# Expert weights split in six pieces, GpSimd's expert 1 behind VectorE's expert 0, and 12 instead of 50 matmuls of ones

## What was changed

Every split of an expert's weights, VectorE's and GpSimd's, is issued as six casts and six subtractions of 128x512 instead of one and one of 128x3072; the semaphore counts only the last cast. GpSimd waits, before its first expert, until VectorE's expert 0 is done. TensorE runs 12 matmuls of ones instead of 50 behind the shared experts of tile 0.

```diff
+PIECE = WEXP // 6
...
             of_part = [big_r[:, ring_at[i] + at:ring_at[i] + at + WEXP] for i in range(2)]
-            engine.tensor_copy(of_part[BIG], whole).then_inc(big_done, 1)
+            pieces = [slice(o, o + PIECE) for o in range(0, WEXP, PIECE)]
+            for w in pieces:
+                ins = engine.tensor_copy(of_part[BIG][:, w], whole[:, w])
+            ins.then_inc(big_done, 1)
             engine.wait_ge(big_done, n)
-            return engine.tensor_tensor(of_part[SMALL], whole, of_part[BIG].bitcast(F32), ALU.subtract)
+            for w in pieces:
+                ins = engine.tensor_tensor(of_part[SMALL][:, w], whole[:, w], of_part[BIG][:, w].bitcast(F32), ALU.subtract)
+            return ins
...
             pool.wait_ge(mid_in, 16 * 3 * (RING - EARLY))
+            pool.wait_ge(e0_parts, 1)
             for e in range(1, E):
...
             shared(0)
-            keep_clock(50)
+            keep_clock(12)
```

## What the kernel has to compute

```python
def _expert(xf, w1, w3, w2):
    return jax.nn.silu(xf @ w1) * (xf @ w3) @ w2
...
x = x + attention(_layernorm(x), ctx, mask, Wq, Wk, Wv, Wo, ...)     # 2 x 1024 rows of 512
xf = _layernorm(x).reshape(T, D)
logits = xf @ router_w + router_b
topk_vals, topk_idx = jax.lax.top_k(logits, 2)
...                                                                  # sparse: -inf but at the two
gates = jax.nn.softmax(sparse, axis=-1)
routed = jax.vmap(_expert, in_axes=(None, 0, 0, 0))(xf, routed_w1, routed_w3, routed_w2)
x = x + jnp.einsum('etd,te->td', routed, gates) + shared experts(xf)
```

## The kernel as it stood

| what | value |
|---|---|
| median of 3 runs | 854.63 us (849.05 to 855.35) |
| the profiled execution | 851.08 us, its span 849.3 us |
| TensorE (PE) busy | 773.2 us, 91% |
| VectorE (DVE) busy | 516.8 us, 61% |
| GpSimd (POOL) busy | 275.4 us, 32% |
| ScalarE (ACT) busy | 243.7 us, 29% |
| chain that ended last | PE 75%, DVE 8%, ACT 6%, issue 6% |
| GpSimd's subtractions of weights | 7, 50.5 us, mean 7212 ns |
| matmuls of ones, whole kernel | 176, 47.4 us, mean 426 ns |

### Profiler output for the unedited kernel

One profiled execution on the slowest core, in us unless ns is written; L12 is line 12 of the kernel. 1 busy time (PEld: TensorE's weight loads), 2 busy tenths in 40 slices (PEclk: granted clock), 3 DMA queues, 4 the chain that ended last, 5 costly groups with the idle time before them and its releaser, 6 DMA issues.

```text
span 849.3 us, 15722 instructions
## 1 busy us (share of the span) xinstructions
PE 773.2 (91%) x4370; PEld 606.0 (71%) x4371; DVE 516.8 (61%) x1611; ACT 243.7 (29%) x758; POOL 275.4 (32%) x275
## 2 busy tenths in 40 slices
PE   0789999997899999999998889999999998999996
PEld 0558877774568888887874647777777776888885
DVE  6466677763466566676662684444444448677775
ACT  3034444442025434454341002222222231000000
POOL 5213333332312242233311591951800005232221
PEclk9898999998899999999999899999999999999999
DMA  9440111111050010103101613753423223223222
GB/s 331 141 163 27 39 38 38 63 39 53 7 176 27 15 37 26 39 14 105 57 25 57 243 44 100 253 173 107 164 99 99 99 74 87 74 87 98 74 86 86
DMA packets 39492, 75.74 MB, mean 89 GB/s; under 512 B 7632, under 2 KB 13776, under 8 KB 38928
## 3 DMA queue, kind: packets, MB, share of 16 engines
q1 hardware_dynamic: 26688, 40.27, 14.7%
q0 software_dynamic: 7568, 25.43, 9.1%
q10 hardware_dynamic: 5184, 9.44, 3.0%
HBM read 48.65 MB, written 26.48 MB: 88 GB/s over the span
## 4 chain that ended last, share of the span: by engine, by line
PE 75%; DVE 8%; ACT 6%; issue 6%; SPq 3%; DMA 2%; ACTq 0%; DVEq 0%; POOL 0%; POOLq 0%
PE s_ps L900 12%; PE s_ps L936 9%; PE m_ps L768 7%; PE o_ps L832 6%; PE s_ps L793 6%; PE p_ps L824 5%; PE o_ps L953 5%; ACT probs L1002 4%; PE m_ps L920 3%; PE s_ps L761 3%; PE p_ps L694 3%; PE m_ps L761 3%; PE o_ps L920 3%; PE m_ps L688 2%; PE p_ps L688 2%
## 5 line engine op out<-in xcount | busy, mean ns | idle before, releaser
L1002 ACT ACTIVATE probs<-probs,neg_max 128x128 f32<-128x128 f32 (+1 forms) x256 | 113.6, 447 | 62.5 <-DVE neg_max L1216 62.5
L900 PE MATMUL s_ps<-big_r,q_r 128*128 x432 | 103.2, 394 | 1.2 <-DVE q_r L1392 1.1
L832 PEld LDWEIGHTS o_ps<-bias_v,p_sb 128*128 128x128 f32 x768 | 94.8, 193 | 3.4 <-DVE o_h L1240 2.3
L1216 DVE CUSTOM_DVE_ANT_0 probs<-s_ps,bias_v 128x128 f32<-128x128 f32 (+1 forms) x256 | 78.0, 354 | 31.3 <-PE s_ps L793 22.1
L793 PE MATMUL s_ps<-big_r,q_r 128*128 128x512 f32 x288 | 95.4, 441 | 1.7 <-DVE bias_v L1171 1.1
L900 PEld LDWEIGHTS s_ps<-big_r,q_r 128*128 128x128 f32 x432 | 79.9, 188 | 23.2 <-issue 7.6
L832 PE MATMUL o_ps<-bias_v,p_sb 128*128 128x32 f32 x768 | 96.1, 269 | 0.0
L620 POOL DMA_INDIRECT expert_in<-h_sb,slot_u x32 | 32.9, 1028 | 178.9 <-DVE slot_u L1276 174.0
L936 PE MATMUL s_ps<-big_r,q_r 128*128 128x512 f32 x336 | 81.8, 400 | 2.6 <-DVE big_r L1321 1.9
L936 PEld LDWEIGHTS s_ps<-big_r,q_r 128*128 128x128 f32 x336 | 63.2, 191 | 16.6 <-DVE big_r L1321 2.7
L824 PE MATMUL p_ps<-ident,probs 128*128 128x128 f32 x384 | 61.5, 284 | 13.6 <-ACT probs L1002 11.9
(11 more groups left out here) (224 smaller groups left out, 1343.4 us busy)
## 6 DMA issues: line engine op xcount, KB each, us to landing
expert_out<-probs ACTq DMA_DIRECT2D x36, 256.0 KB, 2.0
big<-in_L_ffn_routed_w_dram SPq DMA_DIRECT2D x12, 512.0 KB, 7.5
big<-in_L_ffn_routed_w_dram POOLq DMA_DIRECT2D x12, 512.0 KB, 5.9
x_sb<-expert_in SPq DMA_DIRECT2D x19, 256.0 KB, 2.6
xn<-expert_in SPq DMA_DIRECT2D x19, 256.0 KB, 2.8
x_sb<-in_x_dram SPq DMA_DIRECT2D x17, 256.0 KB, 2.7
big<-in_mask_BxSxS_bk_dram SPq DMA_DIRECT2D x4, 1024.0 KB, 9.1
out_dram<-acc SPq DMA_DIRECT2D x16, 256.0 KB, 2.0
```

What stands on the lines that cost most here:

```text
L832: ins = nc.tensor.matmul(o_ps[:, h * DH:(h + 1) * DH], p_sb[n % 2][:, k * P:(k + 1) * P], vals[width][:, tile_k * D + h * DH:tile_k * D + ...
L900: ins = nc.tensor.matmul(bank[k], row_part[k][i][:, c * P:(c + 1) * P], big_r[:, ds(at[k] + (ring_at[j] + c * 2 * F), 2 * F)], start=c == ...
L1002: nc.scalar.activation(p, p, ACT.Exp, bias=neg_max[:, s:s + 1], scale=-1.0, accum_out=row_sum[:, s:s + 1]).then_inc(exp_ok, 1)
L1216: nc.vector.tensor_tensor_reduce(probs[:, width.at(h):width.at(h) + width.keys], src, bias, -SCALE, -2 * MASKED, ALU.add, ALU.min, neg_max ...
```

## Forecast, written ahead of the run

Bound before the routed loop: TensorE's 50 ones, with VectorE's expert 0 and addition ending almost together. Row transposes 8.5 us earlier took 854.6 to 846.1, set at 845.5 us because earlier runs lay high; range 839.5 to 851.0.

## On the chip

Change in run time: -0.7%.

| | before | after |
|---|---|---|
| median, first measurement (22 runs each) | 853.03 us (847.73 to 859.11) | 847.47 us (838.31 to 852.86) |
| ratio, 95% interval | | 0.993 (0.9909 to 0.995) |
| the same kernel measured a second time (12 runs, before 17) | 855.2 us | 846.51 us, ratio 0.9899 (0.9865 to 0.9933) |
| profiled execution, its span | 851.08 us, 849.3 us | 838.31 us, 836.6 us |
| PE busy | 773.2 us | 762.1 us |

What follows compares the result with a forecast made beforehand.

Steps and rivals of the forecast that it cites:

- VectorE's listed 6.67 and 5.78 us: VectorE's split of expert 0: mostly waiting for GpSimd; priced undisturbed at 1.6 + 3.2 us, in six pieces 5.4 us.
- The normalization's 3.77 us: Normalization ahead of expert 0, ending with GpSimd's first cast: would take about 0.5 us with GpSimd waiting.
- Cutting the ones alone would give about 0.8 us: Ones ahead of the row transposes: VectorE's expert 0 and addition end almost together with them, leaving about 0.8 us.
- The start of the routed loop: Row transposes opening the routed loop: would start near 496.8 instead of 505.29, 8.5 us earlier.
- TensorE was said to wait about one us for VectorE: Behind the 12 ones, ending near 495.8: VectorE's addition would be the gate by about one us.
- GpSimd's later start: Expert 1 starts near 496 instead of 487; routed loop would wait not at all or under a us.
- All behind the loop's start shifts with it: Everything after the routed loop's start was to move earlier by the same 8.5 us.
- the unlikely slower case: Costly GpSimd pieces or TensorE's clock falling in the new gap slow first routed pairs: 858 us; over 1% slower, chance 0.04.

## Afterwards

### Why the prediction held, and which step missed

The prediction was 845.5 us with a range of 839.5 to 851.0; measured were 847.47 us and, a second time, 846.51 us. The forecast gain of 8.5 to 9.1 us came out as 5.6 us (853.03 to 847.47) and 8.7 us (855.2 to 846.51).

The main cause of the gain is that VectorE's split of expert 0 no longer queues behind GpSimd's splits of experts 1 and 2: it ends 8.7 to 10.0 us behind the end of VectorE's plan where it ended 18.6 us behind it. The shorter run of ones belongs to it, as the 50 would otherwise have ended last. Neither is enough alone. With the ones cut alone the kernel took 855.34 us, 1.0033 of before; with all but GpSimd's wait it took 856.81 us, 1.0041; with the wait and the pieces but 50 ones, 851.31 us, 0.9969 (0.9937 to 1.0), less than half of the gain; with all three, 0.993 and 0.9899. The six pieces are no part of it: with the wait and 12 ones but whole instructions the kernel took 846.23 us, 0.991.

- VectorE's listed 6.67 and 5.78 us were said to be mostly waiting for GpSimd, 1.6 and 3.2 us without it and 5.4 us in six pieces. Right, with sizes a little short: undisturbed they took 1.75 and 3.36 us whole, and 5.84 us from first to last in pieces.
- The normalization's 3.77 us were said to shrink to about 0.5. Right: 0.55 us.
- "Cutting the ones alone would give about 0.8 us": wrong, and in sign. The forecast left out the hand-over from VectorE to TensorE. In the kernel before, VectorE's addition of tile 0's shared result, on which TensorE waits, ended 0.83 us ahead of the transposes, and this hand-over takes 0.77 us in the changed kernel, so nothing was to be had; the idle time that replaced the ones then cost clock. The first routed product took 7.73 us instead of 5.75, and the kernel became 0.3% slower.
- The start of the routed loop was forecast 8.5 us earlier. Measured from the end of the plan it is 9.9 us earlier in one profile of the changed kernel (20.0 to 10.1) and 8.7 in the other (20.0 to 11.4). Right in size, and partly by luck: VectorE's cast was expected 4.9 us behind the end of the plan and started 2.9 and 4.15 us behind it, while the split and the hand-over took longer than forecast. The difference between the two profiles is the clock of the shared matmuls ahead of it, 7.41 us for 64 in the one and 9.92 in the other. In the kernel before this made no difference: the transposes started 20.0 us behind the plan with 10.20 us for the 64, and with 8.88 in the kernel that only had the ones cut.
- TensorE was said to wait about one us for VectorE behind the 12 ones. It waited 1.50 and 1.99 us; the missing term is again the hand-over.
- GpSimd's later start was said to cost no wait in the loop. Right: the loop took 189.68 us before, 189.70 in the first profile after, and 191.9 in the second, where its first product alone is 2.4 us longer.
- "All behind the loop's start shifts with it": this is the step that missed, in one of the two profiles. In the second profile of the changed kernel the first routed product took 8.20 us, 2.4 more than in the first, at a granted clock of 0.50 behind the new gap. I had put the clock only into the unlikely slower case. What this costs over all runs is not shown. The mean granted clock is 0.9687 and 0.9689 for the changed kernel, 0.9706 for the kernel before beside the second and 0.9711 in a measurement between them, and the runs of one kernel scatter by 0.003 to 0.005. As (1 - clock) times the span that would be 26.5 and 26.3 us of missing clock against 24.6 and 25.1, so 1.2 to 1.9 us more. But this estimate also counts a low clock while TensorE stands idle and loses nothing by it: with the ones cut alone it comes to 6.1 us more, and the time rose by 2.5.

What stays open: why the first measurement shows 5.6 us and the second 8.7, where the traces show 8.7 to 9.9 at the place of the change; the intervals of the two ratios overlap (0.9909 to 0.995, 0.9865 to 0.9933). The fall of the clock in the new gap can be a part of it, but filling the gap with 8 more ones gave a ratio of 0.9882, which can't be told from 0.9899. Stages that nobody changed differ from run to run as well: the shared matmuls of tile 0 took from 7.41 to 10.20 us, and the plan ended anywhere from 480.7 to 491.7 us in the eight profiles.

The Trainium skill, "SBUF — State Buffer", section "SBUF: two separate sides", calls the port pair of VectorE and GpSimd an exclusive lock held for the whole instruction, on which the loser blocks. The traces agree: in the kernel before, VectorE's cast was listed from 491.38 and ended 1.62 us after GpSimd's subtraction did at 496.43. GpSimd was held up in the same way. Its next two instructions there, and two of the same size with VectorE's split already done, from the changed kernel with whole instructions:

```profile
496.38 4.27 POOL L315 CAST big_r<-big 128x3072 fp32r<-128x3072 f32 x1
500.73 9.73 POOL L317 TENSOR_TENSOR big_r<-big,big_r 128x3072 fp32r<-128x3072 f32 x1
```

```profile
497.53 2.75 POOL L320 CAST big_r<-big 128x3072 fp32r<-128x3072 f32 x1 [8.76 <-DVE big_r L324]
500.36 6.81 POOL L324 TENSOR_TENSOR big_r<-big,big_r 128x3072 fp32r<-128x3072 f32 x1
```

VectorE's cast ended at 498.05 and its subtraction at 503.86; from there GpSimd's cast took 2.60 us and its subtraction 6.60, about what they take undisturbed.

### What to carry to other kernels

Where a long VectorE instruction and a long GpSimd instruction on SBUF overlap, compare the listed time with the time from the other engine's end: here 12.5 us listed were 5.1 us of work, and one semaphore wait on the engine with slack, with a shorter filler on TensorE, gave the difference back. A filler that keeps TensorE's clock can be cut only together with the wait that it hides: cut alone it cost 0.3%. How close to the end of that wait it should still reach is not settled here; with 12 ones the clock fell in one of two profiles, with 20 it did not in the one taken. Before crediting two spans of one kernel each with a gain, split them at marks around the change: here a third of the difference lay in a stage that was not touched.

### What the runs showed of the hardware

- Small pieces do not ease the contention. Six casts and six subtractions of 128x512 against GpSimd's took 14.1 us of listed time, one of each of 128x3072 took 12.5 us; with GpSimd idle they took 5.8 and 5.1 us.
- VectorE instructions that read one operand from PSUM and one from SBUF were not held up. The multiplication of g_t, of 128x256, took 0.42 us at 490.26 in the kernel before, while GpSimd's subtraction ran, and 0.42 us at 482.51 in the changed kernel with GpSimd idle; tile 0's addition took 0.68 us in the kernel before, while GpSimd's next subtraction ran.

```profile
490.26 0.42 DVE L1085 SCALAR_TENSOR_TENSOR g_t<-g_t,s_ps 128x256 f32<-128x256 f32 x1
```

```profile
482.51 0.42 DVE L1094 SCALAR_TENSOR_TENSOR g_t<-g_t,s_ps 128x256 f32<-128x256 f32 x1
```

- TensorE's clock fell behind a thin stretch in one profile of the changed kernel and not in the other. In the one with the fall it stood idle for 1.99 us and had only eight transposes of 128x128 in the 4.13 us from the last of the ones to the first routed product; in the other it was 1.50 us and 3.64 us. The Trainium skill, "TensorE: Matmul & The Clock Gate", section "What's actually happening", says that one kernel meets the gate in different phases from run to run; the two profiles agree with that (8.20 and 5.77 us for the same product).
